# Carrying one step later in the first attention layer of a graph network, and moving an index copy in the last

**Profile.** One profiled execution on the slowest core, in us unless ns is written; L12 is line 12 of the kernel. 1 busy time (PEld: TensorE's weight loads), 2 busy tenths in 40 slices (PEclk: granted clock), 3 DMA queues, 4 the chain that ended last, 5 costly groups with the idle time before them and its releaser, 6 DMA issues.

```text
span 7976.5 us, 235225 instructions
## 1 busy us (share of the span) xinstructions
PE 6347.2 (80%) x80590; PEld 5462.1 (68%) x80590; DVE 5976.7 (75%) x21048; ACT 3452.4 (43%) x7642; POOL 5225.1 (66%) x5432
## 2 busy tenths in 40 slices
PE   3666766666776886888868999799998999788886
PEld 2666655656665665555547998699887989577775
DVE  9666665555555997887777888688877888599996
ACT  0222222222222332666644555455554555466664
POOL 1777777777775222777766777577766777477775
PEclk9555555565555886999979999899998999788887
DMA  1100002000001222222211111111111111122221
GB/s 56 62 2 2 2 2 35 16 16 16 16 16 38 49 48 59 39 39 39 39 29 29 29 29 29 24 30 29 29 26 28 29 29 29 38 38 39 39 39 35
DMA packets 492182, 242.78 MB, mean 30 GB/s; under 512 B 267378, under 2 KB 476392, under 8 KB 489255
## 3 DMA queue, kind: packets, MB, share of 16 engines
q1 hardware_dynamic: 318928, 149.99, 8.5%
q0 software_dynamic: 173184, 91.94, 8.0%
HBM read 170.73 MB, written 70.71 MB: 30 GB/s over the span
## 4 chain that ended last, share of the span: by engine, by line
POOL 25%; PE 24%; DVE 22%; issue 21%; DMA 4%; DVEq 2%; ACT 1%; POOLq 0%; SPq 0%; ACTq 0%
PE bank L1714 16%; POOL rows L652 8%; POOL d_sorted L627 8%; POOL d_slots L627 7%; DVE comb L1321 4%; DMA d_sorted<-row_st,pos_st 3%; DVE conv L1138 2%; PE bank L1579 2%; DVE comb L1345 2%; DVE sc_ L1098 2%; PE bank L1692 2%; DVE window L1362 2%; POOL comb L662 2%; PE bank L1704 1%; DVE runmax L1155 1%
## 5 line engine op out<-in xcount | busy, mean ns | idle before, releaser
L652 POOL DMA_INDIRECT rows<-d_tab,idx_st x3321 | 3189.0, 960 | 1338.4 <-issue 928.4
L1943 ACT ACTIVATE conv<-bank 128x512 f32<-128x512 f32 x1476 | 1396.0, 1102 | 731.7 <-PE bank L1692 722.7
L1714 PE MATMUL bank<-comb 128*128 128x160 bf16 x16740 | 1234.2, 234 | 98.7 <-DVE comb L1345 66.8
L1714 PEld LDWEIGHTS bank<-comb 128*128 128x128 bf16 x16740 | 1160.8, 98 | 148.4 <-DVE comb L1345 96.9
L627 POOL DMA_INDIRECT d_sorted<-row_st,pos_st x984 | 943.4, 959 | 322.4 <-issue 288.2
L627 POOL DMA_INDIRECT d_slots<-pay_st,pos_st x784 | 758.4, 967 | 251.4 <-issue 250.8
L1506 PE MATMUL bank<-conv 128*128 128x25 f32 x3536 | 853.9, 368 | 0.0
L1506 PEld LDWEIGHTS bank<-conv 128*128 128x128 f32 x3536 | 816.5, 301 | 0.0
L1321 DVE TENSOR_SCALAR comb<-comb,colid 128x384 bf16<-128x384 f16 x1860 | 506.3, 335 | 375.6 <-PE bank L1714 369.2
L1692 PE MATMUL bank<-fill,conv 32*128 32x64 f32 x23616 | 743.1, 273 | 0.0
L1613 PE MATMUL bank<-comb,conv 128*128 128x320 bf16 x3720 | 599.4, 326 | 159.6 <-ACT conv L1860 158.1
(11 more groups left out here) (332 smaller groups left out, 12752.8 us busy)
## 6 DMA issues: line engine op xcount, KB each, us to landing
rows<-d_tab,idx_st POOLq DMA_INDIRECT x3321
comb<-d_lo SPq DMA_DIRECT2D x372, 96.0 KB
d_sorted<-comb SPq DMA_DIRECT2D x16, 1107.0 KB
rows<-d_sorted SPq DMA_DIRECT2D x123, 144.0 KB, 2.2
d_blk<-conv SPq DMA_DIRECT2D x246, 66.0 KB
comb<-d_lo_a SPq DMA_DIRECT2D x248, 64.0 KB
d_sorted<-row_st,pos_st POOLq DMA_INDIRECT x984, 2.1
d_slots<-pay_st,pos_st POOLq DMA_INDIRECT x784, 2.1
```

The source lines that it names most:

```text
L652: pool.indirect_dma_start(out=rows[b][:, r * f:(r + 1) * f], out_offset=None, in_=D[f"tab{l}"], in_offset=bass.IndirectOffsetOnAxis(ap=idx ...
L1714: last = mm(spread_x[:, j, :, :], oh[:, k, j * P:(j + 1) * P], xparts[:, part, :, :].rearrange("p (a k) f -> p k a f", k=LO)[:, k, :, :], ...
L1943: last = cp(view[:, i, :, :, :], bank[4 + i][:, :].rearrange("p (j b k) -> p j b k", j=R, k=16), ACT.Copy)
```

**Starting point.**

- median of three runs: 7974.75 us (7973.12 to 7974.83)
- the profiled execution: 7978.21 us, span 7976.5 us
- VectorE busy over the span: 5976.7 us (75%)
- TensorE matmul busy: 6347.2 us (80%)
- GpSimd busy: 5225.1 us (66%)
- first layer, 2600 to 2800 us: VectorE 188.08 us, TensorE 174.27 us, granted clock 0.81
- last layer, 7200 to 7400 us: VectorE 191.77 us, TensorE 175.57 us, GpSimd 151.55 us, granted clock 0.83

**Task.**

```python
# first layer                                   # last layer
e   = leaky_relu(a_src[:, src] + a_dst[:, dst] + b, 0.2)   # s = (Q[:, receiver] * K[:, sender]).sum * scale
e   = exp(e - segment_max(e, src))                         # e = exp(s - segment_max(s, receiver))
out = segment_sum(e * hp[dst]) / segment_sum(e)            # num = segment_sum(e * V[sender]) / segment_sum(e)
```

**Patch.** In layer 0 the numerator's carry (`carry_num1`, `carry_num`) of a group moves from the end of the step after it into the middle of the step after that, and VectorE's `block_den` moves ahead of the next group's `scores`. TensorE transposes the finished group g-2 (`outward`) first in its step instead of group g-1 last. In layer 5 the copy of the next indices no longer follows the weighted product, but stands in the next step, behind `choose` and `carry_max`. Layer 1 keeps its order.

```diff
@@ -1141,11 +1141,14 @@
                 def block_sums(g, b):
                     if l == 0:
                         return
+                    if l == 1:
+                        dve.wait_ge(s_wv, a * G + g + 1)
+                        v.tensor_reduce(part[:, 0:pf], prod[:, 0:R * pf].rearrange("p (r c) -> p c r", c=pf), AX.X, ALU.add).then_inc(s_part, 1)
+                        stage(l, g + RING, b)
+
+                def next_rows(g, b):
                     dve.wait_ge(s_wv, a * G + g + 1)
-                    if l == 1:
-                        v.tensor_reduce(part[:, 0:pf], prod[:, 0:R * pf].rearrange("p (r c) -> p c r", c=pf), AX.X, ALU.add).then_inc(s_part, 1)
                     stage(l, g + RING, b)
-
 
                 def carry_max(g, u):
                     n = a * G + g + 1
@@ -1197,6 +1200,8 @@
                     later = not (isinstance(g, int) and g == 1)
                     choose(g)
                     carry_max(g - 1, 1 - u)
+                    if l == 5:
+                        next_rows(g - 1, (b - 1) % RING)
                     choose_pairs(g)
                     block_diff(g - 1, 1 - u)
                     choose_halves(g)
@@ -1220,20 +1225,24 @@
                     block_sums(g, b)
 
                 def plain_body(g, u, b, o, last=False):
+                    later = not (isinstance(g, int) and g == 1)
                     block_max(g, u)
                     carry_max(g - 1, 1 - u)
                     less_max(g, u)
+                    if later:
+                        carry_num1(g - 2, u)
                     carry_diff(g - 1, 1 - u)
+                    if later:
+                        carry_num(g - 2, u)
                     carry_clip(g - 1)
                     if not last:
                         products(g + 1, 1 - u, (b + 1) % RING, o + (b + 1) // RING)
+                    block_den(g)
+                    if not last:
                         scores(g + 1, 1 - u)
-                    block_den(g)
                     carry_den1(g - 1, 1 - u)
                     weighted(g, u, b)
                     carry_den(g - 1, 1 - u)
-                    carry_num1(g - 1, 1 - u)
-                    carry_num(g - 1, 1 - u)
 
                 if l:
                     choose(0)
@@ -1262,9 +1271,10 @@
                         plain_body(g, g % 2, g % RING, g // RING, g == G - 1)
                 else:
                     quads(dve, body, 1)
-                if l:
-                    carry_num1(G - 2, 1)
-                    carry_num(G - 2, 1)
+                if l == 5:
+                    next_rows(G - 1, (G - 1) % RING)
+                carry_num1(G - 2, 1)
+                carry_num(G - 2, 1)
                 carry_max(G - 1, 0)
                 carry_diff(G - 1, 0)
                 carry_clip(G - 1)
@@ -1597,9 +1607,10 @@
                     tr(bank[3][:, pf:pf + H], denS[u][:, :], ident[0:H, 0:H]).then_inc(s_back, 1)
 
                 def body(g, u):
+                    if not (isinstance(g, int) and g == 1):
+                        outward(g - 2, u)
                     rescale(g - 1)
                     inward(g, u)
-                    outward(g - 1, 1 - u)
 
                 def spread_rows(g, u):
 
@@ -1631,6 +1642,7 @@
                         body(2 * i, 0)
                         body(2 * i + 1, 1)
                     body(G - 1, 0)
+                    outward(G - 2, 1)
                     rescale(G - 1)
                     outward(G - 1, 0)
                     return
```

**Predicted.** It took the vector engine, with TensorE close behind, to bound the first layer, and GpSimd's floor and slow TensorE groups to limit the last layer's gain. 22 + 15 = 37 us gave 7938 us, range 7918 to 7958 us.

**After the run.** Run time stayed within half a per cent, down by 0.28%.

The changed kernel takes 7950.95 us (median of 9 runs, 7938.93 to 7959.02) against 7973.12 us for the kernel before (9 runs, 7965.97 to 7975.51). The ratio is 0.9972, with a 95% interval of 0.9962 to 0.9982: faster by 22 us, 14 to 30 us by the interval. The profiled execution has a span of 7949.2 us against 7976.5 us.

A forecast was written before the change was run, and what follows sets the result against it.

The forecast's parts named there:

- First layer, 22 us forecast: First layer: the vector engine's step falls from 4.45 to 4.27 us, 0.18 x 123 groups, about 22 us.
- two waits of VectorE: First layer: waits of 7.1 us ahead of L1190 and 6.5 us ahead of L1176 go, 0.15 us a group.
- result latency: First layer: other work between product and scan, and between the differences and the clip, saves about 0.05 us more.
- the clip would wait for the scan ahead of it: First layer: the clip now waits for the scan just ahead, which gives 0.1 us back.
- Low-clock steps: First layer: slow-clock groups get looser waits on TensorE, since block_max no longer stands behind the carry; no size given.
- Last layer, 15 us forecast: Last layer: moving the index copy gains 15 us of a possible 37, limited by GpSimd and TensorE's slow groups.
- VectorE's own gain: Last layer: the copy behind the choice waits for nothing, about 0.3 us a group for the vector engine, 37 us in all.
- GpSimd's floor: Last layer: GpSimd is nearly full with gathers; with TensorE's slow groups it leaves 15 us of the 37.
- Six gathers and their gaps: Last layer: six gathers on GpSimd need about 7.5 us, against a group of about 7.65 us.
- the ring of four buffers: Last layer: the ring of four groups lends GpSimd's gathers some slack; no size given.
- the other limit that the forecast named: Last layer: TensorE in its slow groups, with GpSimd's floor, holds the gain to 15 us of 37.
- The rival: First layer: denser matmuls lower the granted clock, group near 4.95 us, kernel about 8020 us; chance of slower 0.03.

**Why the prediction was right in its direction and half right in its sizes.**

The forecast was 7938 us, 7918 to 7958, with 0.88 for faster by over 0.2%. Measured were 7950.95 us and a ratio of 0.9972 (0.9962 to 0.9982): inside the range, on the right side, and 22 us gained where 37 were forecast. The change was to be over 0.2%: 0.28% was measured, with 0.18% at the near end of the interval. That the time fell inside the range owes something to luck, as two of the steps below failed and a gain that the forecast had not named made up for part of them.

**The main cause.** The gain is the sum of two parts that do not touch each other. With the first layer's part alone the kernel took 7955.65 us against 7971.97 (0.9983), with the last layer's part alone 7960.14 us (0.9986), and their product is what both gave together. In the first layer VectorE's stream of short instructions got shorter (4.21 us instead of 4.28 where nothing else holds it, and no 4.56 at the loop's edge), and the stretch went from 542.9 to 525.7 us. In the last layer the moved index copy freed VectorE of far more, but the stretch gained only 9 us (934.7 to 925.7 us), because GpSimd's gathers, 7.57 to 7.61 us for a group, became the pace. With one of six gathers left out, the changed order took 877.3 us there and the order before 933.2 us: 56 us instead of 9.

**First layer, 22 us forecast, 17 measured.** The forecast took 0.18 us off a step of 4.45: 0.15 for two waits of VectorE, for ScalarE's copy ahead of the numerator's product and ahead of the clip, and 0.05 for result latency, less 0.1 because the clip would wait for the scan ahead of it. That adds up to 0.10; the other 0.08 rest on the low-clock steps, which the forecast did not price. The 0.1 came as forecast (8.3 us in 92 steps). The wait for ScalarE's copy went (7.1 to 0.0 us in 400 us), but it had stood in lengthened steps alone, and there the block maximum now waits for TensorE, 8.0 us in 400. The denominator waits for the exponentials 8.5 us instead of 2.9, and the idle time as a whole went from 23.8 to 26.0 us. The step that failed is taking a wait's idle time for a gain. The time came from two other places. The short step fell from 4.28 to 4.21 us, since dependent neighbours were pulled apart: 0.07 x 122, about 8.5 us. And the loop's edge, which had stretched every fourth step by 0.27 us, is now hidden: 0.27 x 122 / 4, about 8 us. Of this second gain the forecast had only the idle time ahead of the clip, and took it for a wait of every step.

**Low-clock steps.** The forecast was that they would gain too, since the block maximum no longer stood behind the carry. This step failed. Take the short step and the loop's edge off the mean step, and before 4.48 - 4.285 - 0.07 = 0.13 us are left, after 4.34 - 4.215 = 0.13 us: TensorE's share did not shrink. For the order before a run bears the split out: with four of the eight row sums left out its steps took 4.28 us, but for the loop's edge, and the layer was 16.4 us shorter, 0.13 us a step. For the changed order the split is worked out from the trace alone. One reason why it did not shrink can be seen: the carry's product and scan now stand ahead of the clip, and so inside the ring from the block maximum over the clip, ScalarE, and TensorE back to the next block maximum. With four of eight row sums left out, and TensorE at the low clock throughout, this ring took 4.39 us a step, the order before had most steps at 4.28, and the first layer took 528.7 against 526.5 us. Moving `block_den` ahead of the scores has no effect that can be seen: from clip to the denominator's product it is 0.76 us before and 0.77 us after, set by ScalarE's exponentials.

**TensorE's order.** It did not change, though the diff reads as if it did. "Group g-1 last in a step" and "group g-2 first in the next" are the same place in its stream.

**Last layer, 15 us forecast, 9 measured.** VectorE's own gain was put at 0.3 us a group; it is 0.47 (934.7 to 877.3 us once a gather is taken out), as the idle time of the choice at the loop's edge, 7.2 us in 400, went as well. That GpSimd's floor would take most of it back was forecast, and is the mechanism; its size was off in two ways. Six gathers and their gaps were put at 7.5 us, without a part of the idle time between gathers (6.1 us in 400), and take 7.565 us before and 7.61 us after. And the ring of four buffers was said to lend slack. It lent none: the layer starts with one group gathered, not four, and GpSimd gains only when VectorE is slower. Before, its lead grew from 2.5 us at group 4 to 15.6 at group 120, which VectorE's slow pace had made; after, it stays near 1.45 us from group 8 on. That 1.45 us is the time from the recorded end of a gather to rows in place. The Trainium skill (Perfetto Trace Analysis, DMA Instruction — SWDGE (GPSIMD)) says that the recorded end is the end of descriptor generation and not of the transfer. The trace agrees. TensorE in its low-clock steps, the other limit that the forecast named, shows as none: in the same order the layer took 934.7 us at a granted clock of 0.83 and, with the first layer's part alone in the kernel, 933.6 at 0.93, and with a gather left out VectorE was busy for 399.9 of 400 us.

**The other side.** The rival was a lower clock from denser matmuls, 8020 us. It did not come. The granted clock in the first layer, from 2600 to 3000 us, was 0.85 to 0.86 in the three kernels with the changed carry and all row sums, and 0.81 in the three with the order before, while TensorE did 2027 recorded matmuls there instead of 1960. In the last layer it was 0.83 before and 0.92 after, but that is not the change: it was 0.92 to 0.94 in three other kernels that kept the order before in that layer.

**What to carry to other kernels.**

Before the faster engine is credited with a gain, work out the step of every other engine with its issue gaps in it: a queue that is busy 76% of a layer was full, since each gather of 0.96 us was followed by 0.30 us or more before the next one, in all 738 of the layer. A wait that disappears from a table is a gain only if the step gets shorter, so compare the distribution of steps, not the idle columns, and look for a rhythm in it that matches the loop's body. When work is moved to fill a gap, follow the ring of waits round the other engines once: what is put into the ring costs there, even if it is free on its own engine.

**What the runs showed of the hardware.**

**Fewer matmuls, lower clock.** With four of the eight row sums of a group left out in the first layer, TensorE had a granted clock of 0.50 from 2540 to 3060 us, its level of 1.2 GHz, against 0.80 to 0.90 with all eight, a mix of both levels. In the stretch ahead of it, 2300 to 2500 us, it was at 0.50 as well, and it never rose; with all eight it was 0.50 to 0.61 in that stretch and rose with the layer. TensorE's busy time from 2600 to 3000 us did not fall with the matmuls: 360.5 us for 1287 of them in the order before, where 1960 had taken 348.0. The Trainium skill (TensorE: Matmul & The Clock Gate, Part 1: The HAM clock gate) says that activity releases the throttle, and names 1.2 and 2.4 GHz as the two states. The direction agrees.

**The loop's edge on VectorE.** In the order before, with a row of short instructions on both sides of the hardware loop's edge, one pass in the first layer cost 0.27 us more than a step within it, and in the last layer the choice stood idle 0.46 us once in four steps behind a copy of 0.17 us. In the changed last layer, where an instruction of 1.20 us ends the body, the same edge cost nothing that the trace shows. The trace records the compare-and-branch with 0.06 us, and register work beside it. The Trainium skill (Advanced Engine Details and Errata, Control Flow Timing) has about 108 ns for a compare-and-branch. Both edges here cost more than either.

**Gathers are not of one length.** Of 635 gathers from 7000 to 7800 us 77 took over 0.99 us before the change, of 631 after it 98 did, most of them while VectorE ran a row of short instructions. The mean was 956 ns before, 965 after, 976 in the order before with five gathers, and 945 in the changed order with five. What lengthens one was not isolated.

**Scatter.** The 9 runs of the changed kernel spread over 20 us, those of the kernel before over 10. Why was not looked into.
